# LayerNorm roots guessed by VectorE from the bits, and a new order of its work by group, in a cross-attention and mixture-of-experts kernel

## The diff under test

VectorE makes the guess itself, with one `tensor_scalar` that multiplies the bits of the variance, taken as an integer, by -0.5 and adds a constant; the first Newton step has other constants. ScalarE's guesses and their two kinds of semaphore go. In the passes n = 3 to 7 `normed` (sums' reciprocal and probabilities) stands behind the seven steps of the root and not ahead of them. In all passes `picked` and `pos_` stand ahead of `pay_lo`, the gate rows behind it. On ScalarE the copy of x out of PSUM stands, in the passes 3 to 7, ahead of `pay_hi`.

```diff
+    ROOT_BITS = float(0x5F1FFFF9)
+    ROOT_STEPS = ((-0.703952253, 0.703952253 * 2.38924456), (-0.5, 1.5000003))
...
             for n in range(1, GROUPS + 1):
-                if n <= 2:
-                    root2_guess(n - 1)
                 if n < GROUPS:
                     probs(n)
-                if n > 2:
-                    root2_guess(n - 1)
...
                 xt_(n - 1)
                 if n == 2:
                     pT_copy(2)
+                if 2 < n < GROUPS:
+                    x2_copy(n)
                 pay_hi(n - 1)
                 gate_exp(n - 1)
                 if n == 1:
                     pT_copy(1)
-                if n < GROUPS:
+                if n <= 2:
                     x2_copy(n)
...
+            def guess(y_, v):
+
+                return eng.tensor_scalar(y_.bitcast(I32), v.bitcast(I32), -0.5, ROOT_BITS, ALU.mult, ALU.add)
...
                 eng.wait_ge(q_stat, stat.n)
-                if g >= 1:
-                    eng.wait_ge(s_guess2, g)
-                eng.tensor_scalar(ve2[:, :], mv[:, :, 1], EPS, None, ALU.add).then_inc(s_var, 1)
+                stat.up(eng.tensor_scalar(ve2[:, :], mv[:, :, 1], EPS, None, ALU.add))
+                eng.wait_ge(q_stat, stat.n)
+                root2.up(guess(y2[:, :], ve2[:, :]))
...
             for n in range(1, GROUPS + 1):
                 stats2(n - 1, n if 2 < n < GROUPS else None)
                 weights(n, 2)
-                if 2 < n < GROUPS:
-                    normed(n)
                 if n <= 2:
                     max_(n)
                 for k in range(7):
@@ -1822,6 +1803,8 @@
                     if n == GROUPS - 2:
                         whole_places(k)
                     weights(n, 3 + k)
+                if 2 < n < GROUPS:
+                    normed(n)
                 logits(n - 1)
...
-                pay_lo(n - 1)
                 weights(n, 16)
                 if last:
                     rest_places(0)
-                gate_rows(n - 1, 0)
+                picked(n - 1)
                 weights(n, 17)
                 if last:
                     rest_places(1)
-                picked(n - 1)
-                gate_rows(n - 1, 1)
+                pos_(n - 1)
                 weights(n, 18)
+                pay_lo(n - 1)
                 if last:
                     rest_places(2)
-                pos_(n - 1)
+                gate_rows(n - 1, 0)
                 weights(n, 19)
                 if last:
                     rest_places(3)
+                gate_rows(n - 1, 1)
                 gate_rows(n - 1, 2)
```

More of the change, by code:

```diff
@@ L54, in build @@
     ROW = 2 * D + 4
-    MANTISSA, BIAS, LN2 = 23, 127, 0.6931471805599453
+    MANTISSA, BIAS = 23, 127
+    ROOT_BITS = float(0x5F1FFFF9)
+    ROOT_STEPS = ((-0.703952253, 0.703952253 * 2.38924456), (-0.5, 1.5000003))
     SC_TOP = (74, 77)
@@ L170, in build @@
             "ve2", "y2", "yy2", "vyy2", "z2", "rstd2", "nmr2"))
-        guess0 = sb("guess0", [P, 1])
         xT = [sb(f"xT{n}", [P, GT * P]) for n in range(2)]
@@ L365, in build @@
                      "key_bias1", "keys1", "sdT1", "values1", "values2")
-        p_setup, c_setup, c_exp, c_wrc, c_wkq, s_var1, s_guess1, s_sd, s_sel = (signal(n) for n in (
-            "pe_setup", "act_setup", "exp_loaded", "wr_centred", "wkq_centred", "var1_eps", "rstd1_guess", "sd1",
+        p_setup, c_setup, c_exp, c_wrc, c_wkq, s_sd, s_sel = (signal(n) for n in (
+            "pe_setup", "act_setup", "exp_loaded", "wr_centred", "wkq_centred", "sd1",
             "bias_rows"))
@@ L382, in build @@
         q_wkq = signal("chain_wkq")
-        p_xT, s_xT, p_score, s_smax, s_prob, s_norm, p_pT, s_pT, p_attn, s_var, s_x2, s_guess2, s_xt, s_hi, s_lo, \
+        p_xT, s_xT, p_score, s_smax, s_prob, s_norm, p_pT, s_pT, p_attn, s_x2, s_xt, s_hi, s_lo, \
             s_mask, p_rank, s_pos, p_base = (signal(n) for n in (
-                "pe_xT", "xT", "pe_score", "nmax", "exp", "normed", "pe_pT", "pT", "pe_attn", "var2", "x2",
-                "rstd2_guess", "xt", "pay_hi", "pay_lo", "mask", "pe_rank", "pos", "pe_base"))
+                "pe_xT", "xT", "pe_score", "nmax", "exp", "normed", "pe_pT", "pT", "pe_attn", "x2",
+                "xt", "pay_hi", "pay_lo", "mask", "pe_rank", "pos", "pe_base"))
         s_copy = [signal(f"pay_copy{n}") for n in range(2)]
@@ L598, in gpsimd @@
             eng.memset(onesb[:, :], 1.0)
-            eng.memset(guess0[:, :], 0.5 * LN2 * (BIAS - 0.043)).then_inc(s_ones, 1)
-            for n in range(2):
-                eng.memset(second[:, n:n + 1], float(n))
+            eng.memset(second[:, 0:1], 0.0).then_inc(s_ones, 1)
+            eng.memset(second[:, 1:2], 1.0)
             eng.memset(be2_diag[:, :], 0.0).then_inc(s_diag, 1)
@@ L1153, in values @@
                       bank[7 if v == 1 else 6][:, 0:n * (D + E)].rearrange("p (c d) -> p c d", c=n))
[L1155 to L1167, removed]
             def xT_copy(g):
@@ L1198, in xt_ @@
             def xt_(g):
-                eng.wait_ge(q_root2, 7 * (g + 1))
+                eng.wait_ge(q_root2, 8 * (g + 1))
                 eng.wait_ge(s_x2, g + 1)
@@ L1271, in scalar @@
             keys(0)
-            root1_guess(0)
             key_bias(0)
@@ L1283, in scalar @@
             x2_copy(0)
-            root1_guess(1)
             key_bias(1)
             for n in range(1, GROUPS + 1):
-                if n <= 2:
-                    root2_guess(n - 1)
                 if n < GROUPS:
                     probs(n)
-                if n > 2:
-                    root2_guess(n - 1)
                 if n == 7:
@@ L1452, in stats1 @@
                 stat.up(t)
+            def guess(y_, v):
+                return eng.tensor_scalar(y_.bitcast(I32), v.bitcast(I32), -0.5, ROOT_BITS, ALU.mult, ALU.add)
             def newton(k, v, y_, yy, vyy, z, r):
                 a = y_ if k < 3 else z
+                by, plus = ROOT_STEPS[k // 3]
                 if k % 3 == 0:
@@ L1459, in newton @@
                 if k % 3 == 1:
-                    return eng.scalar_tensor_tensor(out=vyy, in0=yy, scalar=-0.5, in1=v, op0=ALU.mult, op1=ALU.mult)
-                return eng.scalar_tensor_tensor(out=z if k == 2 else r, in0=vyy, scalar=1.5, in1=a, op0=ALU.add,
+                    return eng.scalar_tensor_tensor(out=vyy, in0=yy, scalar=by, in1=v, op0=ALU.mult, op1=ALU.mult)
+                return eng.scalar_tensor_tensor(out=z if k == 2 else r, in0=vyy, scalar=plus, in1=a, op0=ALU.add,
                                                 op1=ALU.mult)
@@ L1474, in var1_ @@
                 eng.wait_ge(q_stat, stat.n)
-                eng.scalar_tensor_tensor(out=ve1[:, tiles], in0=within[:, tiles], scalar=1.0 / D, in1=apart2[:, tiles],
-                                         op0=ALU.mult, op1=ALU.add).then_inc(s_var1, 1)
+                stat.up(eng.scalar_tensor_tensor(out=ve1[:, tiles], in0=within[:, tiles], scalar=1.0 / D,
+                                                 in1=apart2[:, tiles], op0=ALU.mult, op1=ALU.add))
             def root1_(n):
@@ L1481, in root1_ @@
                 v, y_, yy, vyy, z, r = (t[:, tiles] for t in (ve1, y1, yy1, vyy1, z1, rstd1))
+                eng.wait_ge(q_stat, stat.n)
+                root1.up(guess(y_, v))
                 for k in range(6):
[L1483 to L1486, removed]
+                    eng.wait_ge(q_root1, root1.n)
                     root1.up(newton(k, v, y_, yy, vyy, z, r))
@@ L1504, in max_scaled @@
                 eng.wait_ge(q_max, smx.n)
-                eng.wait_ge(q_root1, 7 if g * GT < FIRST else 14)
+                eng.wait_ge(q_root1, 8 if g * GT < FIRST else 16)
                 eng.tensor_tensor(nmax[:, :], smax[:, :], nrstd1[:, g * GT:(g + 1) * GT], ALU.mult).then_inc(s_smax, 1)
@@ L1532, in stats2 @@
                 eng.wait_ge(q_stat, stat.n)
-                if g >= 1:
-                    eng.wait_ge(s_guess2, g)
-                eng.tensor_scalar(ve2[:, :], mv[:, :, 1], EPS, None, ALU.add).then_inc(s_var, 1)
+                stat.up(eng.tensor_scalar(ve2[:, :], mv[:, :, 1], EPS, None, ALU.add))
+                eng.wait_ge(q_stat, stat.n)
+                root2.up(guess(y2[:, :], ve2[:, :]))
             def root2_(k, g):
[L1538 to L1541, removed]
+                eng.wait_ge(q_root2, root2.n)
                 if k == 5 and g >= 1:
```

## What the kernel has to compute

```python
# x (16, 256, 128): 4096 tokens; ctx (16, 64, 128): 64 keys for each batch
n = (x - mean(x)) / sqrt(var(x) + 1e-5)
scores = (n @ Wq.T + bq) @ (ctx @ Wk.T).T * 128 ** -0.5
x = x + softmax(scores) @ (ctx @ Wv.T + bv) @ Wo.T + bo
xt = (x - mean(x)) * rsqrt(var(x) + 1e-5)          # the second root
p = softmax(xt @ Wr + br)                          # 8 experts
probs, idx = top_k(p, 2); probs = probs / probs.sum()
h = layernorm(relu(xt @ W1[e] + b1[e])) * g1[e] + be1[e]      # 512 wide
y = layernorm(relu(h @ W2[e] + b2[e])) * g2[e] + be2[e]
out = x + sum over the 2 chosen experts of probs * y
```

## Baseline

| | us |
|---|---|
| median of 3 runs (267.95 to 270.34) | 269.52 |
| the profiled execution's own time | 265.55 |
| its span | 263.9 |
| VectorE busy, 0 to 263.9 us | 229.3 (87%) |
| ScalarE busy | 210.9 (80%) |
| TensorE busy | 237.2 (90%) |
| VectorE busy of 10 us, from 50, 60, 70, 80, 90, 100 us | 7.16, 6.16, 9.29, 9.65, 8.87, 9.24 |
| ScalarE busy in the same | 8.32, 9.03, 8.93, 8.92, 7.76, 7.50 |

### Profiler output for the unedited kernel

The page is one execution under the profiler, slowest core; times in us unless marked ns, Lnnn a source line. Parts: engine busy times, 40 slices in busy tenths (PEclk is TensorE's granted clock), DMA queues, the critical chain, the costliest instruction groups (busy, mean ns, idle before and its releaser), DMA issues.

```text
span 263.9 us, 10282 instructions
## 1 busy us (share of the span) xinstructions
PE 237.2 (90%) x2960; PEld 193.8 (73%) x2960; DVE 229.3 (87%) x1091; ACT 210.9 (80%) x795; POOL 190.6 (72%) x300
## 2 busy tenths in 40 slices
PE   1999679999888677699999999999999999999994
PEld 1566467767666423499999889999999999998330
DVE  0668986967689988989999989999999999999874
ACT  2466576779888887769999969999999999999700
POOL 8703177777757777868888888888888888888730
PEclk9999985899999759999999999999999999999999
DMA  6999498123324224344334343332315558752366
GB/s 151 317 293 314 120 279 271 42 90 103 131 84 136 88 90 98 85 112 108 84 83 91 77 93 84 73 77 64 85 31 155 144 155 143 158 142 62 98 190 237
DMA packets 48675, 34.56 MB, mean 131 GB/s; under 512 B 26870, under 2 KB 42742, under 8 KB 48619
## 3 DMA queue, kind: packets, MB, share of 16 engines
q1 hardware_dynamic: 38972, 22.80, 32.5%
q0 software_dynamic: 6592, 9.00, 12.1%
q10 hardware_dynamic: 3056, 2.11, 2.7%
HBM read 15.11 MB, written 12.02 MB: 103 GB/s over the span
## 4 chain that ended last, share of the span: by engine, by line
DVE 38%; PE 26%; issue 19%; ACT 6%; DMA 6%; DVEq 3%; SPq 1%; ACTq 0%
PE bank L721 16%; PE bank L725 9%; DVE vo L1901 8%; DMA w2f<-in_L_ffn_W 3%; DVE rs L1942 3%; DVE kq L1894 3%; DVE cx L1931 3%; DVE w2f L1659 3%; DMA x_tok<-in_x 2%; DVEq L1908 2%; ACT ex L1181 2%; DVE st L1919 2%; DVE topi L1579 1%; DVE mv L1925 1%; DVE w1l L1671 1%
## 5 line engine op out<-in xcount | busy, mean ns | idle before, releaser
L667 POOL DMA_INDIRECT slot_rows<-pay,pos x64 | 65.9, 1030 | 27.5 <-issue 18.0
L679 POOL DMA_INDIRECT answers<-vo,words_of x71 | 70.2, 988 | 21.6 <-issue 19.1
L721 PE MATMUL bank<-kb_room,w1h 128*128 128x128 f16 x568 | 55.2, 219 | 0.4 <-issue 0.4
L725 PE MATMUL bank<-w2h,rh 128*128 x284 | 51.4, 219 | 1.2 <-ACT rh L1353 1.2
L725 PE MATMUL bank<-rh 128*128 128x129 f16 x284 | 51.5, 220 | 0.0
L725 PE MATMUL bank<-w2l,rh 128*128 x284 | 51.4, 219 | 0.0
L721 PE MATMUL bank<-kb_room,w1l 128*128 128x128 f16 x284 | 51.2, 219 | 0.0
L1894 DVE SCALAR_TENSOR_TENSOR kq<-bank,rh 128x512 f16<-128x512 f32 x71 | 47.8, 673 | 0.1
L1353 ACT ACTIVATE rh<-bank 128x512 f16<-128x512 f32 x71 | 41.1, 579 | 4.8 <-PE bank L721 2.4
L721 PEld LDWEIGHTS bank<-kb_room,w1h 128*128 x568 | 43.6, 98 | 0.6 <-issue 0.5
L705 POOL DMA_DIRECT2D words_of<-slot_rows x71 | 40.9, 577 | 0.5 <-issue 0.4
(11 more groups left out here) (259 smaller groups left out, 599.0 us busy)
## 6 DMA issues: line engine op xcount, KB each, us to landing
x_tok<-in_x SPq DMA_DIRECT2D x8, 256.0 KB, 7.2
w1f<-in_L_ffn_W SPq DMA_DIRECT2D x2, 1024.0 KB, 9.4
pay<-pay SPq DMA_DIRECT2D x8, 256.0 KB
w1f<-answers SPq DMA_DIRECT2D x8, 256.0 KB
w2f<-answers SPq DMA_DIRECT2D x8, 256.0 KB, 3.3
kb_room<-slot_rows SPq DMA_TRANSPOSE x71
words_of<-slot_rows POOLq DMA_DIRECT2D x71, 1.0 KB
answers<-vo,words_of POOLq DMA_INDIRECT x71
```

Of the source, the lines that this page charges most:

```text
L667: eng.indirect_dma_start(slot_words, bass.IndirectOffsetOnAxis(ap=pos[:, g % 2, k, i:i + 1], axis=0), pay[g % 2][:, k, i, :].bitcast(U32), ...
L679: eng.indirect_dma_start(answers, bass.IndirectOffsetOnAxis(ap=words_of[:, j % NW, 0:1], axis=0), z[j % NZ], None).then_inc(s_ans[j % NZ], 16)
L721: return eng.matmul(dst, lhsT, rhs, start=start, stop=stop)
L725: return eng.matmul(dst, lhsT, rhs, start=start, stop=False, skip_group_check=True)
```

## Measured

New time over old: 1.029, so slower.

The changed kernel took 276.07 us (median of 10 runs, 274.73 to 278.46) and the kernel before 269.83 us (10 runs, 266.06 to 271.95). The ratio is 1.029, with a 95% interval of 1.023 to 1.035: the change made the kernel slower, by some 8 us. The ratio compares only the fast executions of each kernel, those within 1.5% of its fastest, and so differs from that of the two medians (1.023). The execution profiled after took 280.11 us and is longer than the median, that of before (265.55 us) is shorter, so the 14.5 us between the two profiles overstate the loss; they are read here for where it arises. The granted clock overstates it too: it was 0.960 and 0.914 in the two profiled executions, but 0.943 in the mean of 39 executions of the kernel before in the experiments (0.893 to 0.961) and 0.925 in the mean of 12 of the kernel after (0.908 to 0.937).

The account below looks back on a forecast made before the run. It took VectorE's path to the last step of the tables, ahead of TensorE's slot loop, as the bound; some 2.3 us and 0.36 us won, less picked's 0.4 us wait, gave about 2.3 us (0.9%): 267.2 us, range 264.9 to 269.5.

Parts of the forecast that it names:

- The roots fill VectorE's wait for the exponentials.: VectorE, groups 4 to 8: roots (1.4 us) placed ahead fill idle 2.17, 2.18, 2.85, 0.52 and 0 us before the sums' reciprocal.
- The mask comes 2 us sooner and so the matmuls behind the ranks.: Group 4: positions and mask come 2 us sooner, and so the matmuls holding TensorE until 58.45 in the next group.
- Picked waits some 0.4 us in several groups.: VectorE, right behind the mask: picked waits some 0.4 us for TensorE's ranks in several groups, which the low halves filled.
- 0.36 of the last group: VectorE, last group: 0.36 us won, where it waited for the guess.
- What is won by 70 us stays: From 70 us VectorE is full, so what is won by then, some 2.3 us, is expected to stay.
- the slots start 0.77 us behind the last step of the tables: Slot loop: unedited, only shifts; TensorE's first matmuls at 108.37 us come 0.77 us behind VectorE's tables, ending at 107.60.
- The guess: Roots: ScalarE's guess (0.3 us) goes, and VectorE's own guess adds some 0.2 us a group.
- The way to slower that I named: Late probabilities of groups 4, 6, 8 hold TensorE and ScalarE; with picked's waits and W2 load up to 2.5 us: 271 us.
- a later W2 load: Group 1: the low halves come 0.6 us later, and the W2 load is issued behind them.

## Review

### Why the prediction was wrong

I had forecast 267.2 us, 0.9% faster, with a range to 269.5; the kernel took 276.07, 2.9% slower (1.023 to 1.035).

**The main cause.** Two of the moves lose, and they feed each other. First, with the probabilities behind the root, TensorE has nothing to do until they come (11.3 us in four waits, 4.4 us the longest). Its granted clock then is 0.50, 1.2 GHz, in the stretch behind the longest of them, and the attention and the ranks run at half speed. With the low halves and the x copy put back in their old places and the probabilities left late, the kernel was at a ratio of 1.019 to the kernel before; 30 to 50 filler matmuls (matmuls whose result nobody uses) in four of the passes brought it to 0.997. So the clock carries that part of the loss. Second, positions now stand directly behind the mask. VectorE's picked waits for the ranks, matmuls of the mask that TensorE has behind the attention in its program (14.4 us in five waits, none before), and the low halves and the gates, which used to fill that time, come after it. With the same fillers this place of positions costs about 2%: 273.06 us with it and 266.53 without, ratios of 1.020 and 0.997, in two kernels that differ in nothing else. Part of the 2% is again the clock, 0.943 to 0.961 with it and 0.959 to 0.974 without.

**"The roots fill VectorE's wait for the exponentials."** Right: the idle time ahead of the reciprocal, 7.7 us over passes 3 to 6, is gone. But it was moved and not won: VectorE came sooner to picked and waited there, and TensorE waited for the probabilities in place of VectorE for ScalarE.

**"The mask comes 2 us sooner and so the matmuls behind the ranks."** This is the step that failed first. The mask did come 2 us sooner, reckoned from the start of the pass: 7.48 us from nmax to mask in pass 3, where it was 9.45. But I followed VectorE's order only. In TensorE's program the ranks stand behind transposes, scores and attention, which hang on the probabilities; those came at 49.97 us in pass 3 in place of 46.33, the transposes at 50.45 in place of 48.38, and from there to the ranks it took 6.00 us at the lower clock in place of 3.85. The ranks came at 56.45 us and not before 52.23, 2 us later even reckoned from the start of the pass. TensorE's own work ahead of them, not the mask, sets the ranks.

**"Picked waits some 0.4 us in several groups."** The term was sized by the ranks' own duration with TensorE free. It measured 4.35, 4.05, 1.04 and 3.78 us in passes 3 to 6, and 1.19 in pass 2. The sum also took it once: 2.3 us and 0.36 of the last group less 0.4 are the 2.3 that it gave, though it named several groups. Nor did it have the low halves and gates that now follow picked's wait: they alone put 1.5 us more between picked and nmax in pass 2, which ended 2.23 us later (44.76 us in place of 42.53) before any probabilities had moved. With only the guess and the new place of positions that step came at 44.88 us, with old positions and late probabilities at 42.70, and with fillers besides at 43.81.

**"What is won by 70 us stays", 2.3 us.** It did not: the first slot came at 120.09 us, where it had been at 108.37. With low halves, gates and x copy in their old places and with fillers it came at 108.86, no sooner than before either. That the slots start 0.77 us behind the last step of the tables did hold.

**The guess.** I had it at 0.2 us a group and a small net gain; the kernel before with this one thing changed measured a ratio of 1.003 (0.998 to 1.009), with medians 1.0% apart (272.36 and 269.62 us): no gain, and at most a small part of the loss.

**The way to slower that I named**, late probabilities holding TensorE and ScalarE, picked's waits and a later W2 load, was the right one in its first two parts (ScalarE waited 0.4 us for the W2 load and before 1.4, so the third doesn't show), but I gave it 2.5 us at most and a chance of 0.07; added to the 269.5 us of the kernel before that is 272.0 and not the 271 that I wrote. What it lacked was the clock: the profile before shows the clock low behind stretches in which TensorE idled (busy 3.35 of the 5 us from 35 us, clock 0.57 over 40 to 50 us; busy 2.52 of the 5 us from 85 us, clock 0.51 over 90 to 100 us), and I did not ask what more idle time would do. From the mean clocks of all executions, 0.943 and 0.925, and from the 3.3 us that 0.018 of clock went with in the kernel before, the clock makes roughly half of the loss of 6 to 8 us; this is an estimate. The Trainium skill, TensorE: Matmul & The Clock Gate, Part 1, states that the clock follows how busy TensorE has been recently; by that rule, idle time of TensorE is paid a second time in the stretch behind it. The trace agrees: 1.03 us busy of 5, then 0.50 for 10 us.

**What stays open.** Positions in the new place with probabilities ahead measured 1.010 (1.000 to 1.020), not clear of the guess alone. With the x copy as well it was 1.022 (1.017 to 1.028), but the medians are 273.26 and 272.76 us and differ from the ratios by the kernel before beside them (269.62 and 267.07). With fillers the x copy showed no cost in the time, though its profiled execution reached the first slot 2.03 us later. Whether it costs is not settled. Nor were fillers tried in the kernel before, so the 0.997 is no gain of the change, and whether late probabilities cost something at an equal clock as well is not shown: with fillers the clock was 0.959 to 0.974, above the 0.925 to 0.961 of the kernel before beside it. The parts don't add up one by one, since each shifts where the clock falls.

### What to carry to other kernels

Before moving an operation behind others because its own engine waits there, follow its consumer's queue: what stands behind that consumer in program order and comes back to the first engine later. A wait that is filled with work from the same engine is worth something only if the released engine isn't the one that then feeds it. Keep work that depends on nobody (here the low halves) between sending work to another engine and asking for its answer, and let two chains of small dependent operations take turns. Where TensorE is left idle by a reordering, look up in the trace whether its clock falls behind such idle times, and if it does, count the stretch behind at half speed or try fillers; 30 to 50 in each of four passes were worth 1.1% here in one kernel and 2.2% in another.

### What the runs showed of the hardware

The time of one and the same kernel goes with its mean granted clock. Single runs of the kernel before took 265.92 us at 0.960, 266.74 at 0.954, 268.62 at 0.948 and 269.19 at 0.942: 3.3 us for 0.018. The Trainium skill, TensorE: Matmul & The Clock Gate, Part 1, says that the point at which the clock changes varies from run to run. In these four runs of one kernel the mean granted clock did, from 0.942 to 0.960.

The clock also fell in a place where TensorE had idled no more than before: it was 0.50 from 23 to 25 us in the changed kernel and 1.00 in the kernel before, with the same matmuls from 14 to 22 us, their starts within 0.07 us. The two matmuls of 128x512 then took 1.87 us in place of 1.12. What decides it there, these runs don't show.

Small dependent operations of VectorE (4 columns wide) followed each other at 0.19 and 0.22 us from start to start in the kernel after; two independent chains in turns, of 4 to 64 columns, stood at 0.07 to 0.14 in the kernel before.
